# Causal attention: both heads' maxima in one of two double banks, scores in a ring of three single banks

**Profile.** One profiled execution on the slowest core, in us unless ns is written; L12 is line 12 of the kernel. 1 busy time (PEld: TensorE's weight loads), 2 busy tenths in 40 slices (PEclk: granted clock), 3 DMA queues, 4 the chain that ended last, 5 costly groups with the idle time before them and its releaser, 6 DMA issues. The chain is left out here.

```text
span 1348.1 us, 23482 instructions
## 1 busy us (share of the span) xinstructions
PE 1174.7 (87%) x7578; PEld 823.9 (61%) x7578; DVE 817.2 (61%) x1411; ACT 553.3 (41%) x830; POOL 432.5 (32%) x540
## 2 busy tenths in 40 slices
PE   3899968999999999999999789779788499999797
PEld 2688845554545545444443267668677388888585
DVE  1566558668685676786785067557532066667476
ACT  1222100556564464564567623242433155555310
POOL 3343310111111111111111232111254477877563
PEclk9899965669695797997899989879999699999898
DMA  9122340011111111111110000030000378998645
GB/s 259 51 79 78 107 136 1 13 37 37 37 38 38 28 41 31 37 38 37 37 38 2 2 25 0 8 128 1 1 1 1 118 233 297 311 315 311 209 132 188
DMA packets 94572, 117.40 MB, mean 87 GB/s; under 512 B 30435, under 2 KB 56163, under 8 KB 94486
## 3 DMA queue, kind: packets, MB, share of 16 engines
q1 hardware_dynamic: 83206, 89.11, 20.6%
q0 software_dynamic: 8544, 24.67, 6.0%
q10 hardware_dynamic: 2736, 2.43, 0.7%
HBM read 80.45 MB, written 35.18 MB: 86 GB/s over the span
## 5 line engine op out<-in xcount | busy, mean ns | idle before, releaser
L707 DVE TENSOR_REDUCE negmax<-m_ps 128x1 f32<-128x512 f32 (+3 forms) x608 | 369.1, 656 | 120.2 <-PE m_ps L813 73.2
L689 ACT ACTIVATE probs<-s_ps 128x1024 f32<-128x1024 f32 (+3 forms) x384 | 289.8, 810 | 283.0 <-PE s_ps L825 282.9
L803 PE MATMUL m_ps<-k_stack,q_stack 48*128 48x512 f32 (+3 forms) x768 | 239.6, 494 | 39.7 <-DVE negmax L707 13.2
L803 PEld LDWEIGHTS m_ps<-k_stack,q_stack 48*128 48x128 f32 x768 | 117.5, 226 | 203.6 <-DVE negmax L707 146.0
L666 POOL TENSOR_SCALAR_AFFINE_SELECT probs<-probs 128x512 f32<-128x512 f32 x128 | 81.2, 634 | 497.3 <-ACT probs L689 497.3
L839 PE MATMUL o_ps<-probs,v_cur 128*32 128x512 f32 (+3 forms) x1536 | 187.9, 566 | 0.8 <-ACT o_sb L676 0.4
L825 PE MATMUL s_ps<-q_stack,k_stack 50*128 50x512 f32 (+3 forms) x768 | 139.0, 417 | 7.2 <-ACT probs L689 6.0
L1474 PE MATMUL bo_ps<-vb,gate 128*128 128x128 f32 x576 | 89.6, 296 | 19.8 <-POOL gate L1251 11.8
L825 PEld LDWEIGHTS s_ps<-q_stack,k_stack 50*128 50x128 f32 x768 | 81.7, 220 | 31.5 <-ACT probs L689 24.3
L1474 PEld LDWEIGHTS bo_ps<-vb,gate 128*128 128x128 f32 x576 | 81.1, 206 | 30.9 <-issue 15.0
L1272 ACT ACTIVATE gate<-bs_ps 128x512 f32<-128x512 f32 (+1 forms) x96 | 46.7, 491 | 111.9 <-PE bs_ps L1460 111.5
(11 more groups left out here) (261 smaller groups left out, 2329.4 us busy)
## 6 DMA issues: line engine op xcount, KB each, us to landing
AN<-in_ew_dram SPq DMA_DIRECT2D x93, 256.0 KB, 4.0
slot_y<-y_out SPq DMA_DIRECT2D x31, 512.0 KB, 6.1
q_stack<-qk_turned SPq DMA_DIRECT2D x192, 64.0 KB, 2.3
k_stack<-qk_turned SPq DMA_DIRECT2D x96, 64.0 KB, 2.3
qk_turned<-qkT_h SPq DMA_DIRECT2D x16, 320.0 KB, 2.6
qk_turned<-qkT_l SPq DMA_DIRECT2D x16, 320.0 KB, 3.1
Y<-in_X_dram SPq DMA_DIRECT2D x4, 1024.0 KB, 12.0
x_rows<-AN SPq DMA_DIRECT2D x1, 4096.0 KB, 13.6
```

Of the source, the lines that this page charges most:

```text
L689: nc.scalar.activation(probs[u % 3][:, 2 * hp:2 * hp + 2, off:], s_ps[hp][:, :, off:], ACT.Exp).then_inc(s["exped"], 1)
L707: nc.vector.tensor_reduce(out, wide, AX.X, ALU.max, negate=True).then_inc(s["drained"], 1)
L803: last[j] = nc.tensor.matmul(m_ps[(bank + j) % BANKS][:, i * w:(i + 1) * w], qs[par][TILE * j:TILE * j + SHIFT_ROW, hp, tb * P:(tb + 1) * ...
```

**Starting point.**

- median of 3 runs: 1353.31 us (1350.24 to 1359.82)
- the profiled execution: 1349.94 us, span 1348.1 us
- TensorE products / VectorE / ScalarE busy: 1174.7 us (87%) / 817.2 us (61%) / 553.3 us (41%)
- reductions of the maxima (L707): 608, 369.1 us busy
- Exp (L689): 384, 289.8 us busy
- granted clock of TensorE, 260 to 300 / 300 to 340 / 580 to 620 / 620 to 660 us: 0.74 / 1.00 / 1.00 / 0.70

**Computes.**

```python
Qh = Q.transpose(0, 2, 1, 3).reshape(Bs, Hkv, G, Ts, dh)      # G = 4, Ts = 1024, dh = 16
scores = jnp.einsum('bkgtd,bksd->bkgts', Qh, Kh) / jnp.sqrt(jnp.float32(dh))
scores = jnp.where(causal[None, None, None], scores, -jnp.inf)
attn = jax.nn.softmax(scores, axis=-1)
out = jnp.einsum('bkgts,bksd->bkgtd', attn, Vh)
```

**Change tried.** PSUM has eight banks of 512 float32 per partition in both kernels. Before, three single banks served the maxima and two double ones the scores; now two double banks serve the maxima and three single ones the scores, and one bank holds the output in both. A pair of maxima fills one double bank, head j in its half j, and one reduction reads both halves. A transpose takes a whole slot of this ring too. The four score products of a unit each take the next of three banks, each waits for its own bank only, and Exp runs once per head instead of once per couple of heads. Semaphores are split by head, and the order of the instructions of TensorE stays as it was.

```diff
-    BANKS = 3
+    BANKS = 2
+    SCORES = 3
...
-                at += 2 if what[0] == "pair" else 1
+                at += 1
...
-        s_ps = [ctx.enter_context(nc.psum_tensor(f"s_ps{i}", [P, 2, CH], F32)) for i in range(2)]
-        m_ps = [ctx.enter_context(nc.psum_tensor(f"m_ps{i}", [P, CH], F32)) for i in range(BANKS)]
+        s_ps = [ctx.enter_context(nc.psum_tensor(f"s_ps{i}", [P, CH], F32)) for i in range(SCORES)]
+        m_ps = [ctx.enter_context(nc.psum_tensor(f"m_ps{i}", [P, 2, CH], F32)) for i in range(BANKS)]
...
+        def score_bank(u, hp, j):
+            return (G * u + 2 * hp + j) % SCORES
...
                     for hp in range(2):
-                        act.wait_ge(s["scored"], 2 * NU * g + 2 * u + hp + 1)
-                        nc.scalar.activation(probs[u % 3][:, 2 * hp:2 * hp + 2, off:], s_ps[hp][:, :, off:],
-                                             ACT.Exp).then_inc(s["exped"], 1)
+                        for j in range(2):
+                            act.wait_ge(scored[j], 2 * NU * g + 2 * u + hp + 1)
+                            nc.scalar.activation(probs[u % 3][:, 2 * hp + j, off:], s_ps[score_bank(u, hp, j)][:, off:],
+                                                 ACT.Exp).then_inc(s["exped"], 1)
...
-            def max_pair(slot, bank, p):
+            def max_pair(g, bank, p):
                 pair = PAIRS[p]
+                if len(pair) == 2:
+                    out, wide = negmax[:, :, :, :, 0], m_ps[bank][:].rearrange("p j (c h s) -> p j c h s", c=2, h=2)
+                else:
+                    tb, sc, hps, w = pair
+                    out = negmax[:, :, sc, hps[0]:hps[-1] + 1, tb - sc * (CH // P)]
+                    wide = m_ps[bank][:, :, 0:len(hps) * w].rearrange("p j (h s) -> p j h s", h=len(hps))
                 for j in range(2):
-                    src = m_ps[(bank + j) % BANKS]
-                    if len(pair) == 2:
-                        out, wide = negmax[:, :, j, :, 0], src[:].rearrange("p (c h s) -> p c h s", c=2, h=2)
-                    else:
-                        tb, sc, hps, w = pair
-                        out = negmax[:, sc, j, hps[0]:hps[-1] + 1, tb - sc * (CH // P)]
-                        wide = src[:, 0:len(hps) * w].rearrange("p (h s) -> p h s", h=len(hps))
-                    dve.wait_ge(s["filled"], slot + j + 1)
-                    nc.vector.tensor_reduce(out, wide, AX.X, ALU.max, negate=True).then_inc(s["drained"], 1)
+                    dve.wait_ge(maxima[j], NM * g + p + 1)
+                nc.vector.tensor_reduce(out, wide, AX.X, ALU.max, negate=True).then_inc(s["drained"], 1)
...
                 for i, (tb, sc, hp, w) in enumerate(parts):
                     for j in range(2):
-                        if i == 0 and not (isinstance(slot, int) and slot + j < BANKS):
-                            pe.wait_ge(s["drained"], slot + j - BANKS + 1)
+                        if i + j == 0 and not (isinstance(slot, int) and slot < BANKS):
+                            pe.wait_ge(s["drained"], slot - BANKS + 1)
                         last[j] = nc.tensor.matmul(
-                            m_ps[(bank + j) % BANKS][:, i * w:(i + 1) * w],
+                            m_ps[bank][:, j, i * w:(i + 1) * w],
                             qs[par][TILE * j:TILE * j + SHIFT_ROW, hp, tb * P:(tb + 1) * P],
                             ks[par][TILE * j:TILE * j + SHIFT_ROW, sc * CH:sc * CH + w], start=(i == 0),
                             stop=(diag >= CH and i == len(parts) - 1), skip_group_check=True)
...
                 for j in range(2):
-                    last[j].then_inc(s["filled"], 1)
+                    last[j].then_inc(maxima[j], 1)
...
             def scores(g, u, hp, par):
                 tc, sb, off = width(u)
-                if not (isinstance(g, int) and g == 0 and u == 0):
-                    pe.wait_ge(s["exped"], 2 * NU * g + 2 * u + hp - 1)
                 for j in range(2):
                     rows = slice(TILE * j, TILE * j + ROWS)
-                    last = nc.tensor.matmul(s_ps[hp][:, j, off:], ks[par][rows, sb * P:(sb + 1) * P],
-                                            qs[par][rows, hp, tc * CH + off:(tc + 1) * CH], start=True, stop=True)
-                last.then_inc(s["scored"], 1)
+                    n = G * u + 2 * hp + j
+                    if not (isinstance(g, int) and g == 0 and n < SCORES):
+                        pe.wait_ge(s["exped"], G * NU * g + n - SCORES + 1)
+                    nc.tensor.matmul(s_ps[score_bank(u, hp, j)][:, off:], ks[par][rows, sb * P:(sb + 1) * P],
+                                     qs[par][rows, hp, tc * CH + off:(tc + 1) * CH], start=True,
+                                     stop=True).then_inc(scored[j], 1)
```

More of the change, by code:

```diff
@@ L546, in ring_of @@
                 slots[what] = at
-                at += 2 if what[0] == "pair" else 1
+                at += 1
         return slots, at
-    PROLOGUE = 2 * NM + 2 * HEAD + 1
+    PROLOGUE = NM + HEAD + 1
     STEP = ring_of(None)[1]
+    assert STEP % BANKS == 0 and 2 * G * NU % SCORES == 0
     def ring_start(g):
@@ L557, in ring_start, with ring_bank @@
         return PROLOGUE + ring_of(0)[1] + (g - 1) * STEP
-    def ring_bank(g, par):
-        return (ring_start(g) if isinstance(g, int) else PROLOGUE + ring_of(0)[1] + (par + BANKS - 1) * STEP) % BANKS
+    def ring_bank(g):
+        return (ring_start(g) if isinstance(g, int) else PROLOGUE + ring_of(0)[1]) % BANKS
     with ExitStack() as ctx:
@@ L575, in phase_attention @@
         rden = sb_("rden", [P, CH // P, G])
-        s_ps = [ctx.enter_context(nc.psum_tensor(f"s_ps{i}", [P, 2, CH], F32)) for i in range(2)]
-        m_ps = [ctx.enter_context(nc.psum_tensor(f"m_ps{i}", [P, CH], F32)) for i in range(BANKS)]
+        s_ps = [ctx.enter_context(nc.psum_tensor(f"s_ps{i}", [P, CH], F32)) for i in range(SCORES)]
+        m_ps = [ctx.enter_context(nc.psum_tensor(f"m_ps{i}", [P, 2, CH], F32)) for i in range(BANKS)]
         o_ps = ctx.enter_context(nc.psum_tensor("o_ps", [P, CH], F32))
-        s = semaphores(nc, ctx, "a", "padded q0_in0 q0_in1 q0_in2 q1_in0 q1_in1 q1_in2 k_in0 k_in1 k_in2 v_ready filled "
-                 "drained maxed combined shift_hi shift_in0 shift_in1 shift_in2 "
-                 "scored exped masked pv_done o_read rden_done mask_go")
+        s = semaphores(nc, ctx, "a", "padded q0_in0 q0_in1 q0_in2 q1_in0 q1_in1 q1_in2 k_in0 k_in1 k_in2 v_ready maxima0 maxima1 "
+                 "o_turned shift_turned drained combined shift_hi shift_in0 shift_in1 shift_in2 "
+                 "scored0 scored1 exped masked pv_done o_read rden_done mask_go")
         q0_in, q1_in, k_in = [s["q0_in0"], s["q0_in1"], s["q0_in2"]], [s["q1_in0"], s["q1_in1"], s["q1_in2"]], [s["k_in0"], s["k_in1"], s["k_in2"]]
+        maxima, scored = [s["maxima0"], s["maxima1"]], [s["scored0"], s["scored1"]]
         shift_in = [s["shift_in0"], s["shift_in1"], s["shift_in2"]]
         block = ctx.enter_context(nc.Block())
+        def score_bank(u, hp, j):
+            return (G * u + 2 * hp + j) % SCORES
         def width(u):
@@ L594, in shift_slot @@
             if isinstance(g, int) and g == 0:
-                return 2 * NM + 2 * (HEAD // 2)
+                return NM + HEAD // 2
             before = g - 1
             return ring_start(before) + ring_of(before if isinstance(before, int) else None)[0]["turn_shift", 1, 0]
-        def o_slot(g, tc):
-            step = g if tc == 0 else g + 1
-            return ring_start(step) + ring_of(step if isinstance(step, int) else None)[0]["turn_o", -tc, tc]
         @block.sync
@@ L636, in step @@
                 if not static or g + NBUF < NG:
-                    sp.wait_ge(s["scored"], 2 * NU * g + 2 * (LAST0 + 1))
+                    for j in range(2):
+                        sp.wait_ge(scored[j], 2 * NU * g + 2 * (LAST0 + 1))
                     load_q(g + NBUF, par, 0)
-                    sp.wait_ge(s["scored"], 2 * NU * (g + 1))
+                    for j in range(2):
+                        sp.wait_ge(scored[j], 2 * NU * (g + 1))
                     load_k(g + NBUF, par)
@@ L661, in step @@
                     tc, sb, off = width(u)
-                    pool.wait_ge(s["exped"], 2 * NU * g + 2 * u + 2)
+                    pool.wait_ge(s["exped"], G * (NU * g + u + 1))
                     pool.sem_inc(s["mask_go"], 1)
@@ L674, in copy_o @@
                 if not (isinstance(g, int) and g == 0):
-                    act.wait_ge(s["filled"], o_slot(g - 1, tc) + 1)
+                    act.wait_ge(s["o_turned"], 2 * (g - 1) + tc + 1)
                 nc.scalar.copy(o_sb[:, tc], o_ps[:]).then_inc(s["o_read"], 1)
@@ L709, in combine @@
             def combine(g):
                 dve.wait_ge(s["drained"], combine_slot(g))
[L712 to L715, removed]
+                lo, hi = negmax[:, :, 0], negmax[:, :, 1]
@@ L717, in combine_slot @@
+                out = shift[:].rearrange("p (j h n) -> p j h n", j=2, n=TB)
```

(55 more changed lines are left out.)

**Outcome.** The edit cost 17.3% of the run time.

| | kernel before | changed kernel |
|---|---|---|
| time, runs side by side | 1351.78 us (4 runs, 1341.26 to 1359.82) | 1586.71 us (4 runs, 1567.50 to 1632.47) |
| ratio | | 1.173, 95% interval 1.166 to 1.180 |
| profiled execution | 1349.94 us | 1632.47 us |
| mean granted clock | 0.882 | 0.723 |
| last store of attention's output begins at | 773.2 us | 1045.6 us |

The change made the kernel 17% slower; the forecast was 1365 us with a range up to 1410.

What follows compares the result with a forecast made beforehand. The prediction took attention, some 530 us, to be bound by what stops TensorE's fixed order of work. Its terms summed as 1353 - 88 + 100, about 1365 us, with a range of 1312 to 1410 us.

Steps and rivals of the forecast that it cites:

- Stalls for Exp of about 0.65 us in full units and 0.4 us in narrow ones, +100 us: Attention's score products on TensorE: the fourth waits for its unit's first Exp, in 96 full and 96 narrower units, adding 100 us.
- The granted clock may shift either way: TensorE's clock in attention, 0.82 in one stretch and 1.00 in others, may move the time either way; no size given.
- Waits on VectorE taken back, -88 us: Attention's maxima: double banks remove about 120 us of weight-load waits for reductions; 70% of the savings counted, -88 us.
- Wide reductions save 49 us of VectorE: VectorE in attention: one 128x1024 reduction of 1.21 us replaces two taking 1.37, about 49 us less over 304 pairs.
- ScalarE needs 69 us more and may set the pace: ScalarE in attention: two Exps of 601 ns replace one of 1021, 69 us more busy time; may limit full units.

**Why the prediction was wrong.**

**The main cause.** A unit has four score products, the change gives them three banks, and no other work stands between them in TensorE's order. So the fourth waits for the first Exp of its own unit, 192 times, and with these pauses TensorE's clock stays at half for most of attention. With the score side of the change alone (three single banks, the maxima as before) the kernel took 1582.9 us, with four single banks 1339.4 us, the kernel before beside them 1348.7 us. The pauses and the lower clock together are the loss of 17%.

**How much is the pause and how much is the clock.** Attention is cut into stretches of 10 us and sorted by their granted clock (those left out are mixed). And the time of a unit, from its first score product to that of the next unit, is compared with the same unit of the kernel before at the same clock: for each of the twelve places in a step, the median over the steps 2 to 15, added up over the places for which both kernels have such units (their number in brackets).

| kernel | stretches, at clock 0.50, at 1.00 | units at 1.00, share of before | units at 0.50, share of before |
|---|---|---|---|
| before | 54, 9, 31 | 1 | 1 |
| changed | 81, 70, 2 | 1.189 (6) | 1.208 (7) |
| three single score banks alone | 76, 50, 10 | 1.134 (10) | 1.203 (7) |
| four single score banks alone | 54, 12, 27 | 0.998 (12) | 1.000 (7) |
| changed, a pair moved between the score products | 53, 8, 37 | 1.007 (12) | 1.010 (6) |
| changed, third score product issued three times | 66, 22, 30 | 1.145 (12) | 1.208 (7) |

With three banks alone the pause makes a unit 13% longer at full clock and 20% at half; with four banks nothing of that is left. The half clock itself is dearer: in the kernel before, the units of seven places take 26.00 us at 0.50 and 17.91 us at 1.00, 45% more. The 192 units of the kernel before took 534.0 us; each made longer by 13% or 20% according to its clock, they would take about 617 us. With three banks alone they took 757.7 us. So of 224 us some 85 are the pause and some 140 the clock; this is an estimate, and by it the clock is the larger part.

A run bears this out from the other side: with two more products in each pause, the changed kernel became 119 us faster, at a clock of 0.77 instead of 0.55. At half clock the twelve places of a step take 54.99 us in it and 54.75 us in the changed kernel, at full clock the six that both have take 15.79 and 16.15 us. So what it gained is nearly all clock.

**Point by point.**

- *Stalls for Exp of about 0.65 us in full units and 0.4 us in narrow ones, +100 us.* The mechanism was right, and the sum came out near by two errors that offset each other. At full clock the four products of a full unit take 1.57 us instead of 0.74, which is 0.83 more; of a unit of width 128, 0.91 instead of 0.34, which is 0.57 more; and of a full unit at half clock 2.25 instead of 1.20, which is 1.05 more. Summed by the two figures at full clock this is some 134 us, but the whole of attention grew by less: the share that the pause has in the loss is some 85 us by the estimate above. What takes the rest up was not measured; waits that were there before and now overlap the pause are the likely place.
- *The granted clock may shift either way.* This is the step that failed. The prediction gave the clock neither a term in the sum nor a place in the range, as if it did not depend on the change. The clock answered to the change: in 560 to 680 us of the changed kernel it was at 0.50 throughout, although products were in TensorE for 111.6 of 120 us, and it cost some 140 of 224 us. The Trainium skill, TensorE: Matmul & The Clock Gate, section "A second HAM failure mode: psum-queue depth-cycling", describes a bf16 kernel whose TensorE idles briefly and often between groups of matmuls because of its cycle through PSUM banks, so that its clock goes back and forth. The trace agrees in that waits in a cycle through PSUM banks go with a lower clock (70 of 81 stretches at 0.50, against 9 of 54 before); it differs in that the clock mostly stays low here and does not go back and forth.
- *Waits on VectorE taken back, -88 us.* The time did not come back. The weight loads of the maxima still waited 78.3 us for reductions in the changed kernel, against 129.5 us before in the same phase; yet the changed kernel, with three score banks and the double banks of the maxima, took 1586.7 us, no less than three score banks with the old banks of the maxima (1582.9 us). With a pair moved between the score products this wait fell to 16.9 us and the kernel took 1345.0 us, no less than the 1339.4 us of the old maxima banks with four single score banks. So the double banks shorten these waits as was said, and no run shows a gain of time from them; they were not run beside the old score banks, since that takes nine banks. That 70% of the waits of weight loads count as time is the second step that failed (70% of the 121 us are also 85, not 88): TensorE's products themselves were in flight for 506.7 of 540 us before, so only 33 us were left in which they stood idle for any reason.
- *Wide reductions save 49 us of VectorE.* One takes 1.226 us, as estimated (1.21). But VectorE's busy time fell by 15.5 us, from 369.1 to 353.6, because two single ones in a row took 1.29 us and not 2 x 0.684. VectorE was not the limit: with four score banks and the old reductions it is busy for 363.6 of 540 us.
- *ScalarE needs 69 us more and may set the pace.* Its Exps are busy 324.5 us against 289.8, 34.7 us more, and with four banks they cost nothing. It did not set the pace by its load; what counted was when the first Exp of a unit was done (1.07 us after the start of the first score product, at full clock).

**What to carry to other kernels.**

Count the outputs that stand in a row in the in-order engine against the banks of their ring: with a bank fewer than products, each group waits for a consumer of its own, and a bank more (1582.9 to 1339.4 us) or other work in the gap (1586.7 to 1345.0 us) takes that away. Compare paces at the same clock and for the same piece of work. Where the granted clock of TensorE swings in the profile before, price a new pause twice, once in time and once as if the half clock stayed (45% more time for a unit here), and give the second case a place in the range. A wait of weight loads is a candidate for a gain, not a gain: look first at how long TensorE's products themselves sat idle.

**What the runs showed of the hardware.**

The clock can stay at half over hundreds of us in an engine that looks busy. In the changed kernel it reads 0.50 in every stretch of 10 us from 280 to 520 us, with products in flight for 224.7 of these 240 us, and again from 550 to 680, 710 to 840 and 860 to 1030 us. The change did not make it fall more often (five spells at half in attention, by these stretches, against seven in the kernel before); it stayed low longer. In the kernel before it falls too, here after one long pause, and comes back within tens of us (stretches of 2 us; first number after the length is TensorE's busy time, the third last the clock):

```profile
404.00:406.00 2.00, 2.00 (x24) 0.91 (x26) 1.21 (x3) 1.19 (x3) 0.47 (x1) 1.00 0.00 0
406.00:408.00 2.00, 0.74 (x8) 0.04 (x6) 1.10 (x2) 0.55 (x2) 1.16 (x3) 1.00 0.15 41
408.00:410.00 2.00, 0.38 (x2) 0.39 (x4) 0.00 (x0) 0.00 (x0) 0.00 (x0) 0.81 0.24 72
410.00:412.00 2.00, 2.00 (x12) 1.78 (x11) 1.29 (x2) 1.01 (x2) 0.00 (x0) 0.50 0.52 131
...
434.00:436.00 2.00, 2.00 (x10) 0.39 (x4) 0.29 (x1) 1.38 (x2) 0.00 (x0) 0.50 0.33 84
436.00:438.00 2.00, 2.00 (x12) 0.97 (x14) 1.56 (x3) 1.19 (x2) 0.00 (x0) 0.86 0.11 40
```

In the changed kernel TensorE's pauses in 560 to 680 us were (total us, times, longest us):

```profile
PE s_ps L829 <- ACT probs L693: 6.3, 26, 0.3
PE m_ps L806 <- issue: 2.0, 1, 2.0
```

That is 8.3 us in 120, all but one of the pauses 0.3 us or less, and the clock did not come back once. In time these pauses are shorter than at full clock: the fourth product of a full unit finds TensorE idle for 0.26 us at half clock (509.46) and for 0.45 us at full clock (539.95), while the three products ahead of it take 1.20 us together and not 0.63.

The share of time with products in flight does not tell the clock. With the third score product issued three times the clock was at 0.50 from 300 to 350 us although products were in flight for 49.95 of 50 us, and in the last step of the kernel before it was at 1.00 from 730 to 750 us with 17.04 of 20 us. What exactly the chip counts was not measured, and these runs do not settle it; they show that work put into the pauses, needed or not, raises the granted clock of attention (0.55 to 0.77 with idle repeats, and 0.97 from 240 to 580 us with a pair moved there).
